# One graph layer with experts: selection operands in PSUM, one bank for both expert matrices, the first layer on two row tiles

### What does this kernel compute?

```python
h0 = x0 @ W_lin1_0 * z * inv_m
h1 = jnp.einsum('nuc,uv->nvc', x1, W_lin1_1) * z[:, :, None] * inv_m
hid = jax.nn.silu(edge_length_embedded @ fc_w0 / np.sqrt(NB))
w = hid @ fc_w1 / np.sqrt(RN)
xs0 = h0[edge_src]
xs1 = h1[edge_src]
midA = wA * xs0 * sh0
midD = wD * jnp.einsum('euc,ec->eu', xs1, sh1) * INV_SQRT3
midB = (wB * xs0)[:, :, None] * sh1[:, None, :]
midC = wC[:, :, None] * xs1 * sh0[:, None, :]
y = segment_sum(mid, edge_dst)          # per node
out = c_s * self_part + c_x * (y @ W_lin2) * z
x = x + out
for e in range(8):                      # tokens = layernorm(x)
    h = gelu(tokens @ w1[e] + b1[e])
    out = out + combine[:, e:e + 1] * (h @ w2[e] + b2[e])
```

### What was edited?

- The rank numbers (`riota`) are copied into PSUM once, and a block's harmonics once per block (`put_sh`); `compare` and `select` read one operand from there, and `select` is one instruction of 128x512 for each quarter instead of two of 128x256.
- `down` writes the bank that `up` writes (`h_ps`) in the main loop. So the first matrix of an even expert waits for the accumulation of the expert before it, the second matrix of an even expert waits for the Gelu of the odd one, and `take` of the odd expert goes ahead of the messages of quarter 1. The bank that `e_ps` had holds the selection's operands.
- The first layer is two matmuls of 512 columns on two row tiles instead of four of 256 columns on four; it writes the two banks of `w_ps[1]`. Its waits for the node work in `misc` and for the Gelu go, two of them to the later users of that bank. SiLU is one instruction of 128x1024.

Cut from the diff: the sizes and waits of the first layer's weight loads, and the path for unusual inputs, which does not run here.

```diff
@@
         src_s = [sb(f"src_s{k}", [P, BLK * GT], I32) for k in range(2)]
         sh_s = [sb(f"sh_s{k}", [P, BLK * GT, 4]) for k in range(2)]
         zrow = sb("zrow", [P, CW])
-        e8_s = [sb(f"e8_s{v}", [96 + 2 * NB, CW]) for v in range(2)]
+        e8_s = [sb(f"e8_s{v}", [48, WIN]) for v in range(2)]
 
         src_in = [semw(f"src_in{k}") for k in range(2)]
         sh_in = [semw(f"sh_in{k}") for k in range(2)]
@@
             sp.dma_start(zrow[:, :], z[:, bass.ds(c * CW, CW)].to_broadcast((P, CW))).then_inc(zrow_in, 16)
 
         def load_e8(sp, g, v):
-            for k in range(4):
-                half, h = k // 2, k % 2
-                sp.dma_start(e8_s[v][32 * k:32 * k + 2 * NB, :], e8[bass.ds(g, 1), h, :, half * CW:(half + 1) * CW].rearrange("g f e -> (g f) e")).then_inc(e8_in[v], 16)
+            for h in range(2):
+                sp.dma_start(e8_s[v][32 * h:32 * h + 2 * NB, :], e8[bass.ds(g, 1), h, :, :].rearrange("g f e -> (g f) e")).then_inc(e8_in[v], 16)
 
 
 
...
@@
             pair = c2.enter_context(nc.psum_tensor("pair", [P, 2, 512], F32))
             misc = pair[:, 0, :]
             h_ps = pair[:, 1, :].rearrange("p (m n) -> p m n", m=2)
-            e_ps = c2.enter_context(nc.psum_tensor("e_ps", [P, CT, D], F32))
+            operands = c2.enter_context(nc.psum_tensor("operands", [P, 512], F32))
+            sh_ps = operands[:, 0:BLK * GT * 4].rearrange("p (t c) -> p t c", c=4)
+            riota_ps = operands[:, BLK * GT * 4:BLK * GT * 4 + RANKS]
+            hid_ps = w_ps[1][:, :, :, :].rearrange("p b h n -> p b (h n)")
             late_e = [w_ps[k][:, par, :, :] for k in range(2) for par in range(2)]
             late_h = [y_ps[:, :].rearrange("p (m n) -> p m n", m=2), h_ps]
 
             pool_went_on, dve_went_on, g_went_on = sem("pool_went_on"), sem("dve_went_on"), sem("g_went_on")
             xs_in = [[sem(f"xs_in{v}{q}") for q in range(QS)] for v in range(2)]
-            hid_mm, silu_done, w_mm, eq_done, sel_done, mid_done, y_mm, part_done = (
-                sem("hid_mm"), sem("silu_done"), sem("w_mm"), sem("eq_done"), sem("sel_done"), sem("mid_done"), sem("y_mm"), sem("part_done"))
+            hid_mm, silu_done, w_mm, riota_put, sh_put, eq_done, sel_done, mid_done, y_mm, part_done = (
+                sem("hid_mm"), sem("silu_done"), sem("w_mm"), sem("riota_put"), sem("sh_put"), sem("eq_done"), sem("sel_done"), sem("mid_done"), sem("y_mm"), sem("part_done"))
             S_done, yT_mm, yT_taken, o_mm, o_taken = sem("S_done"), sem("yT_mm"), sem("yT_taken"), sem("o_mm"), sem("o_taken")
             X_in = [sem(f"X_in{k}") for k in range(2)]
             X_last_in, xnT_in = sem("X_last_in"), sem("xnT_in")
@@
                 if isinstance(c, int):
                     return [d for d in REACH if 0 <= BLK * c + d < NG]
                 return list(REACH)
-
-            def hidden_ps(half):
-
-                return w_ps[1][:, :, 0, :] if half else pair[:, :, 0:CW]
 
 
             def yT_mms(pe, c, k, half, sources):
@@
                         def silu(g, v):
                             act.wait_ge(hid_mm, g + 1)
                             since(act, w_mm, 4 * g - 4)
-                            for half in range(2):
-                                last = act.activation(hid[v][:, :, half * CW:(half + 1) * CW], hidden_ps(half), ACT.Silu, scale=HID_SCALE)
-                            last.then_inc(silu_done, 1)
+                            act.activation(hid[v][:, :, :], hid_ps, ACT.Silu, scale=HID_SCALE).then_inc(silu_done, 1)
 
                         def take_part(g, slot, b, r):
                             act.wait_ge(y_mm, 4 * g + 4)
@@
                     bad = pe.value_load(flag[0:1, 0:1], min_val=0, max_val=1)
                     with pe.If(bad == 0):
                         def first_layer(g, v, k):
-                            pe.wait_ge(e8_in[v], 64 * k + 64)
+                            pe.wait_ge(e8_in[v], 32 * k + 32)
                             since(pe, mid_done, 4 * g - 4)
-                            for n in range(4):
-                                at = slice(32 * n, 32 * n + 2 * NB)
-                                last = pe.matmul(hidden_ps(n // 2)[:, n % 2, :], fc0_s[at, :], e8_s[v][at, :], start=True, stop=True)
+                            for h in range(2):
+                                at = slice(32 * h, 32 * h + 2 * NB)
+                                last = pe.matmul(hid_ps[:, h, :], fc0_s[at, :], e8_s[v][at, :], start=True, stop=True)
                             last.then_inc(hid_mm, 1)
 
                         def second_layer(g, v, q):
@@
                                 pe.wait_ge(t_hi_done, c + 1)
                                 pe.wait_ge(t_lo_done, c + 1)
                             since(pe, gelu_done, NE * c + e - late)
+                            if not late and e % 2 == 0:
+                                since(pe, acc_done, NE * c + e)
                             up_mms(pe, c, k, e, tiles_of(c), late_h[e % 2] if late else h_ps)
 
                         def down(c, e, late=False):
                             if isinstance(c, int) and c == 0 and e == 0:
                                 pe.wait_ge(moe_w_in, 16)
-                            pe.wait_ge(gelu_done, NE * c + e + 1)
+                            pe.wait_ge(gelu_done, NE * c + e + (1 if late or e % 2 else 2))
                             since(pe, acc_done, NE * c + e - 3 * late)
-                            down_mms(pe, c, e, tiles_of(c), late_e[e % 4] if late else e_ps)
+                            down_mms(pe, c, e, tiles_of(c), late_e[e % 4] if late else h_ps)
 
                         def step(i, s):
                             g, v, b, r, half = 8 * i + s, s % 2, 2 * i + s // 4, s % 4, s // 4
@@
 
                             second_layer(g, v, 0)
                             if more:
-                                if r == 1 and exists(b - 2):
-                                    pe.wait_ge(bias_added, b - 1)
-                                if r == 2 and exists(cA):
-                                    pe.wait_ge(o_taken, cA + 1)
-                                if r == 3 and exists(cA):
-                                    pe.wait_ge(shifted, cA + 1)
-                                if exists(b - 2):
-                                    pe.wait_ge(gelu_done, NE * (b - 2) + 2 * r + 2)
                                 first_layer(g + 1, 1 - v, 4 * i + (s + 1) // 2)
                             if not isinstance(g, int) or g > 0:
                                 sum_up(g - 1, 1 - v, QS - 1)
@@
 
                             if more:
                                 pe.wait_ge(silu_done, g + 2)
-                            elif r == 1:
-                                pe.wait_ge(bias_added, b - 1)
                             second_layer(g, v, 1)
                             if exists(cm):
                                 up(cm, km, es[0])
                             if r == 1 and exists(cA):
+                                if exists(b - 2):
+                                    pe.wait_ge(bias_added, b - 1)
                                 to_yT(cA, kA, 0)
                             sum_up(g, v, 0)
 
@@
                                 pe.wait_ge(yT_taken, 2 * cA + 1)
                                 to_yT(cA, kA, 1)
                             if r == 2 and exists(cA):
+                                pe.wait_ge(o_taken, cA + 1)
                                 turn(cA)
                             if exists(cm):
                                 up(cm, km, es[1])
...
@@
                 def _(dve):
                     bad = dve.value_load(flag[0:1, 0:1], min_val=0, max_val=1)
                     with dve.If(bad == 0):
+                        def put_sh(g, half, i):
+                            dve.wait_ge(sh_in[half], 16 * i + 16)
+                            since(dve, sel_done, 4 * g)
+                            dve.tensor_copy(sh_ps[:, :, :], sh_s[half][:, :, :]).then_inc(sh_put, 1)
+
                         def compare(g):
                             since(dve, sel_done, 4 * g)
-                            dve.tensor_tensor(eq[:, :, :], riota[:, None, :].to_broadcast((P, GT, RANKS)),
+                            dve.tensor_tensor(eq[:, :, :], riota_ps[:, None, :].to_broadcast((P, GT, RANKS)),
                                               rank[:, bass.ds(g * GT, GT)][:, :, None].to_broadcast((P, GT, RANKS)), ALU.is_equal).then_inc(eq_done, 1)
 
-                        def select(g, v, half, r, i, q):
+                        def select(g, v, b, r, q):
                             if q == 0:
                                 dve.wait_ge(eq_done, g + 1)
-                                if r == 0:
-                                    dve.wait_ge(sh_in[half], 16 * i + 16)
+                                dve.wait_ge(sh_put, b + 1)
                             since(dve, y_mm, 4 * g + q - 7)
-                            at = r * GT + q * SUBS
```

(38 more changed lines are left out.)

### Where does the old version spend its time?

The page is one execution under the profiler, slowest core; times in us unless marked ns, Lnnn a source line. Parts: engine busy times, 40 slices in busy tenths (PEclk is TensorE's granted clock), DMA queues, the critical chain, the costliest instruction groups (busy, mean ns, idle before and its releaser), DMA issues.

```text
span 2141.4 us, 58975 instructions
## 1 busy us (share of the span) xinstructions
PE 1989.1 (93%) x22925; PEld 1518.5 (71%) x22925; DVE 1717.6 (80%) x3638; ACT 738.3 (34%) x1176; POOL 1523.6 (71%) x1588
## 2 busy tenths in 40 slices
PE   5567999999999999999999999999999999999998
PEld 5335677677677677677777777777777777777787
DVE  7468887887887877987877987987888888878863
ACT  4211333333333332342332433433333333333423
POOL 1577777777777777777777777777777777777730
PEclk9888899999999999999999999999999999999999
DMA  7745444444444434434434434434434434434420
GB/s 241 266 128 168 124 121 116 129 120 114 128 114 122 125 114 126 125 113 128 125 111 128 125 111 128 125 111 128 124 111 128 126 111 130 123 113 128 121 61 13
DMA packets 130744, 267.99 MB, mean 125 GB/s; under 512 B 38886, under 2 KB 71214, under 8 KB 130254
## 3 DMA queue, kind: packets, MB, share of 16 engines
q0 software_dynamic: 76768, 211.52, 33.9%
q1 hardware_dynamic: 50000, 46.09, 7.1%
q10 hardware_dynamic: 3712, 6.71, 0.9%
HBM read 244.79 MB, written 19.40 MB: 123 GB/s over the span
## 4 chain that ended last, share of the span: by engine, by line
POOL 35%; PE 31%; issue 15%; DVE 14%; DMA 1%; DVEq 1%; POOLq 0%; ACT 0%
POOL xs L778 35%; PE e_ps L567 6%; PE w_ps L951 5%; DVE mid L652 4%; PE pair L481 4%; PE y_ps L660 3%; PE y_ps L658 3%; DVE mid L651 2%; PE pair L524 2%; PE pair L525 1%; DVE sel L1171 1%; PE pair L526 1%; DVE X L641 1%; PE pair L493 1%; DVE mid L650 1%
## 5 line engine op out<-in xcount | busy, mean ns | idle before, releaser
L778 POOL DMA_INDIRECT xs<-h_table,src_s x1564 | 1513.6, 968 | 532.1 <-issue 516.6
L650 DVE TENSOR_TENSOR mid<-w_ps,xs 128x512 f32<-128x512 f32 x392 | 269.8, 688 | 272.8 <-PE w_ps L951 163.8
L951 PE MATMUL w_ps<-fc_s,hid 64*128 64x256 f32 x3136 | 452.4, 408 | 14.1 <-ACT hid L806 14.1
L652 DVE TENSOR_TENSOR mid<-w_ps,xs 128x768 f32<-128x768 f32 x392 | 371.4, 948 | 0.0
L651 DVE TENSOR_TENSOR mid<-w_ps,xs 128x768 f32<-128x768 f32 x392 | 371.4, 947 | 0.0
L567 PE MATMUL e_ps<-w_s,g_s 128*128 128x256 f32 x1448 | 364.6, 396 | 0.6 <-DVE X L641 0.6
L951 PEld LDWEIGHTS w_ps<-fc_s,hid 64*128 64x128 f32 x3136 | 274.7, 189 | 124.3 <-issue 81.7
L660 PE MATMUL y_ps<-mid,sel 128*32 128x128 f32 x9408 | 338.6, 278 | 0.0
L660 PEld LDWEIGHTS y_ps<-mid,sel 128*32 128x32 f32 x9408 | 280.7, 113 | 71.2 <-issue 5.6
L567 PEld LDWEIGHTS e_ps<-w_s,g_s 128*128 128x128 f32 x1448 | 265.1, 193 | 63.6 <-issue 34.9
L806 ACT ACT_TABLE_LOAD x91 | 116.8, 1283 | 560.2 <-PE w_ps L941 547.1
(11 more groups left out here) (134 smaller groups left out, 1839.3 us busy)
## 6 DMA issues: line engine op xcount, KB each, us to landing
xs<-h_table,src_s POOLq DMA_INDIRECT x1564
xnT<-xnT_d SPq DMA_DIRECT2D x25, 256.0 KB
e_s<-in_e SPq DMA_DIRECT2D x392, 16.0 KB
h_table<-hrow SPq DMA_DIRECT2D x24, 256.0 KB, 3.6
xnT_d<-X_all ACTq DMA_DIRECT2D x4, 1536.0 KB
X<-in_x SPq DMA_DIRECT2D x24, 256.0 KB, 3.1
out<-X SPq DMA_DIRECT2D x24, 256.0 KB
X_all<-in_x POOLq DMA_DIRECT2D x6, 896.0 KB, 11.7
```

The source lines that it names most:

```text
L650: dve.tensor_tensor(mk[:, :, 0:8:7, :], wk[:, :, 0:2, :], x_rows[:, :, None, 0:MUL].to_broadcast((P, n, 2, MUL)), ALU.mult)
L652: return dve.tensor_tensor(mk[:, :, 4:7, :], wk[:, :, 3, None, :].to_broadcast((P, n, 3, MUL)), vec, ALU.mult)
L778: pool.indirect_dma_start(xs[v][:, q, pos, :], None, h_table, bass.IndirectOffsetOnAxis(ap=src_s[half][:, r * GT + q * SUBS + pos:r * GT + ...
L951: last = pe.matmul(w_ps[q % 2][:, par, h, :], hid[v][at, h, q * P:(q + 1) * P], fc1_s[at, :], start=True, stop=True)
```

### How fast was the old version?

| | |
|---|---|
| median of 3 runs | 2144.27 us |
| profiled execution: its time, its span | 2143.14 us, 2141.4 us |
| TensorE busy, share of the span | 1989.1 us, 93% |
| VectorE busy | 1717.6 us, 80% |
| GpSimd busy | 1523.6 us, 71% |
| ScalarE busy | 738.3 us, 34% |
| granted TensorE clock, mean | 0.979 |
| chain that ended last | GpSimd 35%, TensorE 31%, issue 15%, VectorE 14% |
| one selection product (L1171), 784 of them | 296.5 us busy, 420 ns each |
| comparison (L1158), between 500 and 1800 us | 684 ns each |

### What was expected?

GpSimd's gathers were taken to set the pace; their relief, with the other terms, brought four groups from 81.4 to about 80.7 us, 17 us less over 24.5 fours: 2128 us, 2105 to 2160 eight times in ten.

### Did it help?

The kernel now needs 1.8% more time.

The changed kernel takes 2181.13 us (median of 5 runs, 2179.49 to 2194.36) against 2144.27 us: the ratio is 1.0185, 95% interval 1.0169 to 1.0200, so it is slower by about 37 us.

The account below looks back on a forecast made before the run.

Parts of the forecast that it names:

- The step that failed: Even expert's first matrix waits for the accumulation before it: 0.1 to 0.3 us where TensorE leads, otherwise more but mostly hidden.
- The rival that it named: Shared bank's handover stalls TensorE about 0.5 us a group beyond the longer first layer: about 2160 us; slower given 0.26.
- The slack: TensorE and VectorE together have 1.4 to 2.8 us to spare in four groups, from VectorE's waits for gathered rows.
- The relief of GpSimd: With one operand of comparison and selection in PSUM, gathers stop colliding: 18 ns on 1564 gathers, at most 28 us.
- The first layer: On two row tiles instead of four, TensorE's call takes 0.44 us more a group, 1.8 us in four groups.
- The wait that goes: TensorE's first layer no longer waits for the residual: 17.3 us in 16 blocks, 1.1 us in four groups.
- The merged selection: One selection instruction saves VectorE an estimated 0.06 us a quarter, some 1 us in four groups, less one copy.

### Why was the prediction wrong?

The forecast was 2128 us (2105 to 2160), faster; measured were 2181 us, slower by 1.85%.

- **Main cause.** The one PSUM bank for both expert matrices costs 34 us, near all of the 37. In the changed kernel the first matrix of every even expert (`up`) writes a bank that VectorE must first have read out, and VectorE gets to that accumulation late. TensorE waits 1.36 us for it in a block of four groups of 2048 edges, and 1.9 to 2.4 us in blocks at full clock. With the longer first layer in both and the selection's operands in SBUF, sharing the bank costs 34 us (2153.1 against 2187.2 us); giving the odd experts a bank of their own brings that kernel back to 2155.2 us. In the changed kernel itself, moving the accumulation ahead of one selection instruction gives 2154.7 us. TensorE's waits in all are 3.0 us a block, as before (3.1), and its work has grown by the longer first layer; with the first layer alone changed they are 1.9 us, and 3.2 with the bank shared as well.
- **The step that failed.** The prediction had this term as "0.1 to 0.3 us where TensorE leads, more where VectorE is behind, which then mostly hides". It did not hide, and the sum gave it no time of its own: this is the step that failed worst. The rival that it named, a handover that stalls TensorE by half a microsecond in each group on top of the longer first layer, is what happened, with 0.34 us a group on average and about 0.5 in blocks at full clock. The price given for it, 2160 us, does not follow from the prediction's own sum: 80.7 us for four groups and four times 0.5 make 82.7, 1.3 more than 81.4, which over 24.5 fours gives about 2176 us.
- **The slack.** It was said that GpSimd sets the pace and that TensorE and VectorE have 1.4 to 2.8 us to spare in a block, read from VectorE's waits for gathered rows. But VectorE's wait for a gather is slack of VectorE at that one place, and not of TensorE. TensorE worked 78.4 of 81.5 us in each block before, in a fixed order, and none of its named waits was for a gather. GpSimd's queue without a gap shows that it had no slack either, not that all else had some.
- **The relief of GpSimd.** The collisions of gathers with VectorE's comparison and selection went, as forecast: a gather takes 951 ns instead of 968. Of the 28 us put down as the most this could give, at most 6 were seen. In the changed kernel GpSimd's wait for products rose from 10.7 to 66.4 us in 1300; with the operands put back into SBUF the time grew by 6 us only, and in two further kernels, whose first layer computes half of its columns, the one with the operands in PSUM (2175.3 us) was no faster than the one with them in SBUF (2172.6 us).
- **The first layer.** Forecast 0.44 us longer a call, measured 0.42, from 0.64 to 1.06. The wait that goes was forecast at 1.1 us a block and measured at 1.24; it was called the residual's, but its line, L637, is the addition of the experts' bias. Alone, the first layer cost 11 us (2153.1 against 2142.1 us). In the changed kernel it is mostly masked: halving its columns gave 6 us of 41 (15 with the operands in SBUF), since `up` then waited longer for VectorE's accumulation.
- **The merged selection** saved 0.07 us a quarter (0.75 to 0.68 us), where 0.06 was estimated. Merging and operands in PSUM together are what the change gains, about 6 us; which of the two it is, no run separates, and the blocks at full clock do not show it.

In sum, with the parts changed in this order: first layer +11, shared bank +34, selection in PSUM and merged -6, which makes +39 where 37 us were measured.

Two rules of the Trainium skill bear on this. Its page "SBUF — State Buffer" (SBUF: two separate sides) says that VectorE, with two SBUF inputs, and GpSimd, reading SBUF, take turns at a shared pair of ports, the later one blocked until the other ends. The trace agrees that they collide: between 500 and 1800 us, the 376 gathers that met a comparison or a selection took 1004 ns on average and the 646 others 947; with one input in PSUM these are 953 and 950. It does not show a gather held up to the other's end: one that began 0.10 us after a comparison took 1.41 us, 0.46 more than the usual, where the comparison still had 0.59 us to run. By that rule alone the time would have come out shorter, which it did not.

Its page "TensorEngine Tiling (Array Packing)" (Gotcha 1: PSUM Pressure) says that different row tiles must write different banks at any one time. Here four row tiles need four banks and two need two; of the two more that the kernel before used, one (`h_ps`) now serves both matrices of the experts. No run here has four row tiles in the changed layout, and none shows what a collision does.

It stays open whether the gathers, colliding, would hold the kernel before at its 81.5 us a block if TensorE had less to do: every kernel timed here took on average at least as long a block as they need.

### What carries over to other kernels?

Before crediting an engine's relief, add up what the others do in their own order over one period: if one of them is at work for 96% of it, as TensorE was here, an engine beside it with no gaps may be no more than tied with it, and relieving it gains little. When two products share a buffer that had one each, put a price on the handover by laying out the reader's own queue from the last event that both engines share; its length against the writer's is the wait, and work that the writer saves ahead of it goes for the most part into the wait. Then look at what stands in that queue ahead of the reading instruction: moving one of 0.68 us was worth 26 us here.

### What did the runs show of the hardware?

Past the first 250 us of the profiled execution of the changed kernel, TensorE was granted half its clock (1.2 GHz instead of 2.4) for 6.8 us once in each block from 816 to 1335 us, and for 3.4 us now and then elsewhere; in the kernel before, only for single stretches of 3.4 us. The windows (us, busy time of each engine with instructions, granted clock, DMA share, GB/s) before, then after, and of the latter one stretch alone:

```profile
900.00:1000.00 100.00, 96.74 (x1136) 73.69 (x1138) 83.23 (x171) 35.43 (x56) 75.94 (x80) 1.00 0.41 121
```

```profile
900.00:1000.00 100.00, 96.64 (x1019) 69.98 (x1020) 78.13 (x143) 34.25 (x48) 72.87 (x78) 0.93 0.41 118
...
901.60:908.40 6.80, 6.80 (x44) 3.91 (x40) 4.63 (x8) 2.89 (x3) 5.01 (x6) 0.50 0.50 140
```

TensorE is as busy in both windows of 100 us, but ran 1019 matmuls in the second, where the changed kernel at full clock ran 1087 and 1111 (600 to 700 and 700 to 800 us). All seven stretches of 6.8 us began 0.4 to 0.6 us after the end of a wait of 1.4 to 1.7 us of the first layer for VectorE's products (counted as in the table of waits, with 0.07 us of overlap that the row does not have), as here:

```profile
900.99 1.49 PE L937 MATMUL w_ps<-e_s,fc_s 16*128 16x512 f32 x4 [1.35 <-DVE mid L650]
902.41 1.08 PE L656 MATMUL y_ps<-mid,sel 128*32 128x256 f32 x8
```

Blocks with such a stretch took 85.2 to 85.5 us, and those at full clock 83.1 to 83.4. Waits of that length, and up to 2.2 us, stand in the kernel before as well; about half of them have no stretch at half clock behind them, and the others one of 3.4 us. What decides between the two was not tried.
